# Attention of the last queries in pairs, and weight pieces, squares and evictions in another order

## The chip, the cores and the metric

The kernel runs on one Trainium2 chip, on 8 cores at once. Each core computes two of the sixteen batch entries; the cores exchange nothing. The metric is the device time in microseconds (us) of the slowest core, and the time of a kernel is the median of several executions.

## What is computed

One block of a vision tower. A state-space convolution makes the tokens h (192 rows of 512 per batch entry), then attention with 16 heads in 4 groups is added, then a router over 64 experts:

```python
K = 2.0 * jnp.einsum('chn,hnl->chl', C, V).real                       # h: tokens
qkv = jnp.einsum('bsh,ph->bsp', x, weight_qkv).reshape(b, s, NKV, GROUP)
scores = jnp.einsum('bsgqd,btgd->bgqst', q, k) * scale                # causal mask
attn = jax.nn.softmax(scores, axis=-1)
out = jnp.einsum('bgqst,btgd->bsgqd', attn, v)
return jnp.einsum('bse,he->bsh', out.reshape(b, s, NH * D), weight_proj)
...
logits = jnp.einsum('th,eh->te', flat, router_weight) + router_bias   # softmax, top 8
h = h + attention(layernorm(h)); h = h + ffn(layernorm(h))
```

## The kernel before

**Precision by parts.** Each operand of the large products is kept as a high and a low part in float16, and a product is three matmuls: high x high, low x high, high x low. A result in PSUM is evicted twice: ACT (ScalarE) writes the high part (`high_part`, L810), then DVE (VectorE) subtracts it and writes the low part (`low_part`, L1113). Weights arrive in float32 and are split the same way, in eleven pieces of rows for the q, k, v weights (`high_weights` L780, `low_weights` L1098) and eight of the output weights (`high_output_weights` L804, `low_output_weights` L1105). The scale of the output weights comes from sums of their squares, four of them made on ACT (L796) and four on DVE (L1092).

**Order on TensorE (PE).** First the token stage: small matmuls on 64x64 tiles (L464, L466), evicted by ACT (`store_sub`, L768), stored and loaded again by SP's DMA queue as token tiles H (`load_tokens`); SP then issues the four loads of output weights (L433). Then, from 52 us on, the projections `A0` of the first group for the first 128 queries of both batch entries, `values(0)`, the third token tile turned (`xx(2)`), `values(1)`, and `R0`, the projections of the last 64 queries. Then for each of four groups g: `scores(g)`; the projections of the next group (`project`, L542, 60 matmuls of 384 columns); output products of group g-1 (`output_group`, L608, 12 matmuls of 512 columns for each of three token tiles j); `turn_probs(g)`, transposes of the probabilities (L573, L578, L582); and four attention tasks `attend(g, t)`. Tasks t = 0 and 1 are the first 128 queries of the two batch entries: three matmuls of 512 columns each (L596). Tasks 2 and 3 are the last 64 queries of each: three times a matmul over the first 128 keys (L600, all 128 rows of the array) followed by one over the last 64 keys (L601, 64 rows), 256 columns each. In the groups 1 and 2, `output_group(g-1, 2)` stands between the two halves of the attention; in group 3 all three output groups stand ahead of `turn_probs`. After group 3 come its own output products and the router.

**Ring of results.** The PSUM results of these tasks take five banks in turn. `take(task)` waits until the task five places earlier is evicted (`free`, counted by DVE's low parts).

**Softmax of a group.** DVE masks the scores and takes maxima (`mask_max`, L1134, ending in L1138), ACT does the exponentials (L870), DVE the reciprocals (L1142), POOL (GpSimd) multiplies (L951 to L954) and so releases `turn_probs`. On DVE the low weights and squares stand in the code between these steps: piece 6 of the weights between the two maxima of group 0, three squares ahead of the reciprocals of group 0, piece 8 after task `("V", 2)`, which is `values(2)`, ahead of the evictions of group 0's attention. The order on every engine is the order in which the code is written; nothing is reordered by a scheduler.

## Time and profile before

| | us |
|---|---|
| median of 3 runs | 183.34 (182.52 to 199.92) |
| the profiled execution's own time | 182.41 |
| its span on the slowest core (core 2) | 180.3 |
| spans of the eight cores | 179.1 to 180.3 |

| engine | busy us | share of the span |
|---|---|---|
| PE, matmul | 155.8 | 86% |
| DVE | 135.8 | 75% |
| ACT | 114.5 | 63% |
| POOL | 54.5 | 30% |

All times below are us from the start of the span, or durations, on core 2 unless another core is named. Busy time is an average over stages; which engine ends last changes from stage to stage. In the timeline a row "x12" is twelve instructions of one form merged, and the bracket at its end is the idle time before the first of them and what ended it. Rows of matmuls carry modelled ends, so starts are compared.

### The profile page before, as it was taken

To read this page: it belongs to the slowest core of one execution; us is meant where nothing else is said; L and a number is where in the kernel's file an instruction comes from. 1 tells how busy PE (TensorE), PEld (TensorE's weight loads), DVE (VectorE), ACT (ScalarE), POOL (GpSimd) and SP (SyncE) were. 2 spreads that over 40 slices of the span, in tenths; PEclk is the share of its full clock that TensorE was granted. 3 is DMA by queue.
4 is the path that set the end of the run, shared out by engine and by line. 5 is a ranking of instruction groups with operands and counts; after the bars stand their busy time and mean duration, and the time that the engine had idled before them with its cause. 6 is when DMAs were issued, how large, how long until landed. Compare 5 with 4: busy or idle time off the path is not lost.

```text
span 180.3 us, 3671 instructions; the slowest of 8 cores (179.1 to 180.3 us)
## 1 busy us (share of the span) xinstructions
PE 155.8 (86%) x1359; PEld 101.0 (56%) x1359; DVE 135.8 (75%) x389; ACT 114.5 (63%) x260; POOL 54.5 (30%) x76
## 2 busy tenths in 40 slices
PE   0075959975999999997999999999999999999991
PEld 0022847765988568655356646476546564545760
DVE  2999999999689975999899595477756293537663
ACT  3079787997952178897786974279906297611350
POOL 2620289999220100086000620002500006201380
PEclk9999999998799999999999999999999999999999
DMA  5999991224432799100000000000000000000005
GB/s 81 297 297 334 306 341 62 46 51 90 81 61 34 225 267 367 80 0 0 0 4 0 0 0 4 0 4 0 4 0 0 0 4 0 0 0 0 4 0 175
DMA packets 9569, 14.50 MB, mean 80 GB/s; under 512 B 6928, under 2 KB 7440, under 8 KB 8528
## 3 DMA queue, kind: packets, MB, share of 16 engines
q1 hardware_dynamic: 9296, 14.01, 26.5%
q10 hardware_dynamic: 256, 0.26, 0.5%
q8 instruction: 11, 0.18, 0.5%
q14 instruction: 6, 0.05, 0.1%
HBM read 12.70 MB, written 1.57 MB: 79 GB/s over the span
## 4 chain that ended last, share of the span: by engine, by line
PE 44%; DVE 28%; POOL 10%; ACT 7%; DMA 4%; issue 4%; DVEq 0%; ACTq 0%; POOLq 0%
PE four L608 13%; PE four L542 11%; PE four L525 5%; DVE w_arena L1098 4%; ACT P L870 3%; DVE P L1134 2%; PE four L596 2%; POOL P L951 2%; PE four L601 2%; POOL P L953 2%; PE four L600 2%; DMA H<-ssm_out 2%; POOL cp_u L935 2%; PE four L573 2%; PE four L693 2%
## 5 line engine op out<-in xcount | busy, mean ns | idle before, releaser
L542 PE MATMUL four<-xT,w_arena 128*128 128x384 f16 (+2 forms) x300 | 40.2, 294 | 0.4 <-ACT xT L810 0.4
L542 PEld LDWEIGHTS four<-xT,w_arena 128*128 128x128 f16 x300 | 26.7, 98 | 12.9 <-DVE w_arena L1098 0.4
L608 PE MATMUL four<-wp_arena,oT 128*128 128x512 f16 x144 | 32.4, 379 | 0.0
L951 POOL TENSOR_TENSOR P<-P,rec 128x512 f32<-128x512 f32 x8 | 9.2, 1150 | 73.3 <-DVE rec L1142 73.3
L870 ACT ACTIVATE P<-P,nmx,alpha 128x128 f32<-128x128 f32 (+1 forms) x48 | 23.9, 498 | 3.2 <-DVE nmx L1138 3.0
L608 PEld LDWEIGHTS four<-wp_arena,oT 128*128 128x128 f16 x144 | 14.0, 98 | 15.7
L464 PE MATMUL four<-cosine,cp_re 64*64 64x64 f32 x192 | 15.3, 258 | 3.2 <-POOL cp_im L941 3.2
L464 PEld LDWEIGHTS four<-cosine,cp_re 64*64 64x64 f32 x192 | 13.6, 161 | 5.1 <-issue 2.2
L1098 DVE SCALAR_TENSOR_TENSOR w_arena<-w_arena,w_scale 128x1024 f16<-128x1024 f32 (+2 forms) x11 | 15.1, 1384 | 1.0 <-ACT w_arena L780 1.0
L1113 DVE SCALAR_TENSOR_TENSOR PT<-four,PT 128x512 f16<-128x512 f32 (+1 forms) x16 | 9.1, 618 | 8.8 <-ACT PT L810 8.8
L810 ACT ACTIVATE PT<-four 128x512 f16<-128x512 f32 (+1 forms) x16 | 7.7, 550 | 12.2 <-PE four L573 12.2
L466 PE MATMUL four<-phase,cp_im 64*64 64x64 f32 x192 | 15.1, 253 | 0.0
L810 ACT ACTIVATE oT<-four 128x512 f16<-128x512 f32 (+1 forms) x16 | 7.6, 490 | 10.5 <-PE four L601 10.4
L1113 DVE SCALAR_TENSOR_TENSOR oT<-four,oT 128x512 f16<-128x512 f32 (+1 forms) x16 | 8.3, 552 | 7.9 <-ACT oT L810 7.8
L466 PEld LDWEIGHTS four<-phase,cp_im 64*64 64x64 f32 x192 | 13.8, 168 | 0.0
L780 ACT ACTIVATE w_arena<-w_arena,w_scale 128x1024 f16<-128x1024 f32 (+2 forms) x11 | 13.1, 1221 | 0.9 <-ACT S L768 0.9
L935 POOL TENSOR_TENSOR cp_u<-xc,phase 128x512 f32<-128x512 f32 x6 | 9.9, 1649 | 10.9 <-DVE phase L1035 10.3
L945 POOL TENSOR_TENSOR rstd<-rstd,cst 128x1 f32<-128x1 f32 x6 | 3.6, 594 | 27.6 <-DVE rstd L1119 27.6
L1134 DVE CUSTOM_DVE_ANT_0 P<-four,cst 128x128 f32<-128x128 f32 (+1 forms) x48 | 11.8, 309 | 0.0
L810 ACT ACTIVATE qT<-four 128x256 f16<-128x256 f32 (+1 forms) x32 | 8.4, 322 | 4.5 <-PE four L542 4.5
L1113 DVE SCALAR_TENSOR_TENSOR qT<-four,qT 128x256 f16<-128x256 f32 (+1 forms) x32 | 9.5, 348 | 2.3 <-ACT qT L810 2.3
L525 PE MATMUL four<-kT,qT 128*128 128x128 f16 (+1 forms) x144 | 10.5, 228 | 0.7 <-DVE oT L1113 0.4
(179 smaller groups left out, 311.6 us busy)
## 6 DMA issues: line engine op xcount, KB each, us to landing
wp_arena<-in_wp SPq DMA_DIRECT2D x4, 1024.0 KB, 11.3
w_arena<-in_wq SPq DMA_DIRECT2D x3, 1280.0 KB, 21.4
w_arena<-in_wq SPq DMA_DIRECT2D x1, 2304.0 KB, 14.9
ssm_out<-S SPq DMA_DIRECT2D x10, 64.0 KB, 1.8
H<-ssm_out SPq DMA_DIRECT2D x4, 128.0 KB, 3.3
out<-z SPq DMA_DIRECT2D x2, 256.0 KB, 2.0
tab<-in_phase_constants SPq DMA_DIRECT2D x1, 384.0 KB, 6.4
par<-in_par SPq DMA_DIRECT2D x1, 336.0 KB, 4.6
```

Of the source, the lines that this page charges most:

```text
L464: pe.matmul(o, pair_at(cp_re[rows, n % CP_SLOTS], s).rearrange("p q r -> p (q r)"), pair_at(cosine[rows, sub(n), A_LEN:], s), start=True, ...
L466: mm = pe.matmul(o, pair_at(cp_im[rows, n % CP_SLOTS], s).rearrange("p q r -> p (q r)"), pair_at(phase[rows, sub(n), A_LEN:], s), start=Fa ...
L525: mm = pe.matmul(b, lhs_of(i, l), rhs_of(i, r), start=(i == 0 and c == 0), stop=(last and i == n - 1 and c == 2))
L542: mm = pe.matmul(b[:, 0:cols.stop - cols.start], w_parts[:, row, l, k, :], xT[:, r, k, cols], start=(l + r + k == 0), stop=(r == 1 and k = ...
L608: mm = pe.matmul(acc[j][:, :], oT[:, l, h, j * P:(j + 1) * P], wp[:, g * QPG + h, r, :], start=(g == 0 and h == 0 and c == 0), stop=(g == ...
L780: act.activation(w_parts[:, r0:r1, 0], w_f32[:, r0:r1], ACT.Copy, scale=w_scale[:, 0:1] if r0 < ROWS0 else w_scale[:, 1:2]).then_inc(w_hi, 1)
L810: ins = act.activation(out_, in_of(of(task)), ACT.Copy, scale=scale)
L870: e = act.activation(t, t, ACT.Exp, bias=nmx[:, b2, i:i + 1], scale=alpha[:, min(g, 1):min(g, 1) + 1], accum_out=sums[:, b2, i:i + 1])
L935: pool.tensor_tensor(cp_of(cp_u), x_of(0, n, xc), a_of(phase, n), ALU.mult)
L1098: dve.scalar_tensor_tensor(out=w_parts[:, r0:r1, 1], in0=w_f32[:, r0:r1], scalar=w_scale[:, 0:1] if r0 < ROWS0 else w_scale[:, 1:2], in1=w ...
L1113: ins = dve.scalar_tensor_tensor(out=to, in0=in_of(of(task)), scalar=s, in1=leading, op0=ALU.mult, op1=ALU.subtract)
L1134: ins = dve.tensor_tensor_reduce(o, s, m, 1.0, -3e38, ALU.add, ALU.max, mx[:, b2, c:c + 1])
```

## The change

It has six parts, all in order or grouping; apart from one weight piece that becomes two DVE instructions, every operation is still done with the same shape and on the same engine.

1. Attention of the last queries: the tasks 2 and 3 of a group are no longer done one after the other with full and half matmuls in turn. `attend_rest(g)` takes both banks, does the six matmuls over the first 128 keys for both, then the six over the last 64 keys, the two batch entries in turn.
2. `turn_probs` of group 3: the third output group of group 2 is cut in two. Two heads stand ahead of the transposes, the other two behind the wait for the second batch entry's probabilities and ahead of its transposes.
3. `project` does high x high, weight high x token low, weight low x token high, and waits for the low weights only ahead of the last.
4. Weight pieces on DVE: piece 6 goes behind both maxima of group 0; piece 8 goes from the end of group 0 to behind both maxima of group 1. Piece 0 is split into two instructions, the second behind the tokens' low parts.
5. Squares on DVE: 1 and 3 go between the two reciprocals of group 0, 5 and 7 behind the low parts of the projections 2 and 3 of group 1.
6. ACT evicts the first two token tiles ahead of the last `store_sub`.

```diff
@@ -370,12 +370,11 @@
...
-        SPLIT_AFTER = {("V", 0): ("rows", 5), ("T", 0, 3): ("rows", 7), ("V", 2): ("rows", 8),
+        SPLIT_AFTER = {("V", 0): ("rows", 5), ("T", 0, 3): ("rows", 7),
                        ("A", 2, 1): ("rows", 9), ("A", 2, 2): ("rows", 10), ("A", 3, 1): ("output", 4), ("A", 3, 2): ("output", 5)}
         SPLIT_BEFORE = {1: (0, 1), 2: (2, 3), 3: (6, 7)}
         ACT_SQUARES_AFTER = {("R0", 1): (0,), ("R0", QPG): (2,), ("A", 1, 2): (4,), ("A", 1, 3): (6,)}
-        DVE_SQUARES_BEFORE_REST = ((1,), (3, 5))
-        DVE_SQUARES_AFTER = {("A", 1, 2): (7,)}
+        DVE_SQUARES_AFTER = {("A", 1, 2): (5,), ("A", 1, 3): (7,)}
@@ -535,12 +534,14 @@
 
             def project(task, row, cols, x_task=None):
                 b = take(task)
-                for l, r in ((0, 0), (1, 0), (0, 1)):
-                    if x_task and (l, r) != (1, 0):
+                for l, r in ((0, 0), (0, 1), (1, 0)):
+                    if x_task and l == 0:
                         ready_part(r, x_task)
+                    if l:
+                        pe.wait_ge(w_split, row + 1)
                     for k in range(KT):
                         mm = pe.matmul(b[:, 0:cols.stop - cols.start], w_parts[:, row, l, k, :], xT[:, r, k, cols],
-                                       start=(l + r + k == 0), stop=(r == 1 and k == KT - 1))
+                                       start=(l + r + k == 0), stop=(l == 1 and k == KT - 1))
                 mm.then_inc(full, 1)
 
@@ -565,9 +566,12 @@
                                            lambda t, r: kT[:, r, b2, :])
                     mm.then_inc(full, 1)
 
-            def turn_probs(g):
+            def turn_probs(g, between=()):
                 for b2 in range(2):
                     pe.wait_ge(probs, 2 * g + b2 + 1)
+                    if b2 == 1:
+                        for j, heads in between:
+                            output_group(g - 1, j, heads)
                     b = take(("T", g, b2))
                     for h in range(QPG):
                         mm = pe.transpose(b[:, h * P:(h + 1) * P], P0[:, b2, h, :], ident)
@@ -585,21 +589,33 @@
             def attend(g, t):
 
                 b = take(("D", g, t))
-                turned = ("T", g, t if t < BATCH else 3)
                 v = slice(g * D, (g + 1) * D)
-                if g == 0 and t == BATCH:
+                for l, r in ((0, 0), (1, 0), (0, 1)):
+                    if (l, r) != (1, 0):
+                        ready_part(r, ("T", g, t))
+                    mm = pe.matmul(b[:, :], V[:, l, t, v], PT0[:, r, t, :, 0:S0], start=(l + r == 0), stop=(r == 1))
+                mm.then_inc(full, 1)
+
+            def attend_rest(g):
+
+
+                v = slice(g * D, (g + 1) * D)
+                to = [take(("D", g, BATCH + b2))[:, 0:QPG * S1] for b2 in range(BATCH)]
+                for b2 in range(BATCH):
+                    for l, r in ((0, 0), (1, 0), (0, 1)):
+                        if (l, r) != (1, 0):
+                            ready_part(r, ("T", g, 2))
+                        pe.matmul(to[b2], V[:, l, b2, v], PT0[:, r, b2, :, S0:SEQ], start=(l + r == 0), stop=False)
+                if g == 0:
                     ready(("V", 2))
                 for l, r in ((0, 0), (1, 0), (0, 1)):
                     if (l, r) != (1, 0):
-                        ready_part(r, turned)
-                    if t < BATCH:
-                        mm = pe.matmul(b[:, :], V[:, l, t, v], PT0[:, r, t, :, 0:S0], start=(l + r == 0), stop=(r == 1))
-                    else:
-                        b2 = t - BATCH
-                        half, o = slice(b2 * S1, (b2 + 1) * S1), b[:, 0:QPG * S1]
-                        pe.matmul(o, V[:, l, b2, v], PT0[:, r, b2, :, S0:SEQ], start=(l + r == 0), stop=False)
-                        mm = pe.matmul(o, V[half, l, TT - 1, v], PT1[half, r, :, :], start=False, stop=(r == 1))
-                mm.then_inc(full, 1)
+                        ready_part(r, ("T", g, 3))
+                    for b2 in range(BATCH):
+                        half = slice(b2 * S1, (b2 + 1) * S1)
+                        mm = pe.matmul(to[b2], V[half, l, TT - 1, v], PT1[half, r, :, :], start=False, stop=(r == 1))
+                        if r == 1:
+                            mm.then_inc(full, 1)
@@ -648,7 +664,7 @@
             bound(1)
 
             for j in range(QPG + 1):
-                pe.wait_ge(w_split, j + 1)
+                pe.wait_ge(w_hi, 1 + next(n for n, (r0, r1) in enumerate(W_PIECES) if r0 <= j < r1))
                 project(("A0", j), j, slice(0, 2 * P), ("XX", 1))
             pe.wait_ge(w_split, ROWS0)
             values(0)
@@ -660,24 +676,26 @@
                 scores(g)
                 if g < NKV - 1:
                     for j in range(QPG + 1):
-                        pe.wait_ge(w_split, row_end(g) + j + 1)
+                        pe.wait_ge(w_hi, 1 + next(n for n, (r0, r1) in enumerate(W_PIECES) if r0 <= row_end(g) + j < r1))
                         project(("A", g + 1, j), row_end(g) + j, slice(0, PT))
-                early = 2 if g < NKV - 1 else TT
+                early = TT - 1
                 if g == 1:
                     pe.wait_ge(router_centred, 1)
                 if g > 0:
                     ready(("D", g - 1, TT))
                     for j in range(early):
                         output_group(g - 1, j)
-                turn_probs(g)
+                    if g == NKV - 1:
+                        output_group(g - 1, TT - 1, range(QPG // 2))
+                turn_probs(g, [(TT - 1, range(QPG // 2, QPG))] if g == NKV - 1 else ())
                 if g == 0:
                     bound(2)
                     values(2)
-                for t in range(2 * BATCH):
-                    if g > 0 and t == BATCH:
-                        for j in range(early, TT):
-                            output_group(g - 1, j)
+                for t in range(BATCH):
                     attend(g, t)
+                if 0 < g < NKV - 1:
+                    output_group(g - 1, TT - 1)
+                attend_rest(g)
 
@@ -844,9 +862,9 @@
                 high_weights(n)
             store_sub(4)
             act.preload_act_table(ACT.Exp)
-            store_sub(5)
             for task in TASKS[0:2]:
                 high_part(task)
+            store_sub(5)
 
             def high_parts(tasks_):
                 for task in tasks_:
@@ -854,8 +872,8 @@
                     if task in SPLIT_AFTER:
                         kind, n = SPLIT_AFTER[task]
                         high_weights(n) if kind == "rows" else high_output_weights(n)
-                    if task == ("V", 1):
-                        high_weights(6)
+                    if task[0] == "V" and task[1] > 0:
+                        high_weights(4 + 2 * task[1])
                     for n in ACT_SQUARES_AFTER.get(task, ()):
                         square_output_weights(n)
                     if task == ("A", 1, QPG):
@@ -1092,8 +1110,8 @@
                 own(dve.scalar_tensor_tensor(out=squared, in0=wp_f32[:, h0:h1], scalar=1.0, in1=wp_f32[:, h0:h1],
                                              op0=ALU.mult, op1=ALU.mult, accum_out=wp_squares[:, n:n + 1]))
 
-            def low_weights(n):
-                r0, r1 = W_PIECES[n]
+            def low_weights(n, rows=None):
+                r0, r1 = rows or W_PIECES[n]
                 dve.wait_ge(w_hi, n + 1)
                 dve.scalar_tensor_tensor(out=w_parts[:, r0:r1, 1], in0=w_f32[:, r0:r1],
                                          scalar=w_scale[:, 0:1] if r0 < ROWS0 else w_scale[:, 1:2], in1=w_parts[:, r0:r1, 0],
@@ -1237,9 +1255,10 @@
             for j in range(BATCH):
                 centre_tokens(j)
             norm(1)
-            low_weights(0)
+            low_weights(0, (0, 1))
             for task in TASKS[0:2]:
                 low_part(task)
+            low_weights(0, (1, 2))
             low_weights(1)
             low_weights(2)
             scale(1)
@@ -1273,16 +1292,18 @@
             low_parts(TASKS[INDEX[("V", 0)]:INDEX[("S", 0, 0, 0)]])
             for g in range(NKV):
                 mask_max(g, 0)
+                mask_max(g, 1)
                 if g == 0:
                     low_weights(6)
-                mask_max(g, 1)
+                elif g == 1:
+                    low_weights(8)
                 for n in SPLIT_BEFORE.get(g, ()):
                     low_output_weights(n)
-                for b2 in range(2):
-                    if g == 0:
-                        for n in DVE_SQUARES_BEFORE_REST[b2]:
-                            square_output_weights(n)
-                    reciprocals(g, b2)
+                reciprocals(g, 0)
+                if g == 0:
+                    for n in (1, 3):
+                        square_output_weights(n)
+                reciprocals(g, 1)
                 low_parts(TASKS[INDEX[("S", g, 1, 1)] + 1:INDEX[("D", g, 2 * BATCH - 1)] + 1])
 
             def add_tile(j):
```

Three places, as the instructions stand on their engines, with the semaphores that each waits for. The first is PE, the attention of the last queries in group 2. PT is the turned probabilities, V the values. Before, the first six of twelve rows, which then come again:

```order
L600 MATMUL four<-PT,V 128x256 [waits part_hi,free]
L601 MATMUL four<-PT,V 128x256
L600 MATMUL four<-PT,V 128x256
L601 MATMUL four<-PT,V 128x256
L600 MATMUL four<-PT,V 128x256 [waits free]
L601 MATMUL four<-PT,V 128x256
```

Now, all of it (L608 is the old L600, L616 the old L601):

```order
L608 MATMUL four<-PT,V 128x256 [waits part_hi,free]
L608 MATMUL four<-PT,V 128x256
L608 MATMUL four<-PT,V 128x256 [waits free]
L608 MATMUL four<-PT,V 128x256 [waits part_hi]
L608 MATMUL four<-PT,V 128x256
L608 MATMUL four<-PT,V 128x256 [waits free]
L616 MATMUL four<-PT,V 128x256 [waits part_hi]
L616 MATMUL four<-PT,V 128x256 x3
L616 MATMUL four<-PT,V 128x256 [waits free]
L616 MATMUL four<-PT,V 128x256
```

Full and half matmuls took turns eleven times; now there is one change, in the middle.

The second is PE in group 3, from the third output group (oT, wp_arena: attention outputs and output weights) to the transposes of the probabilities P. Before:

```order
L608 MATMUL four<-wp_arena,oT 128x512 [waits wp_split]
L608 MATMUL four<-wp_arena,oT 128x512 x11
L573 MATMUL four<-cst,P 128x128 [waits free,probs]
L573 MATMUL four<-cst,P 128x128 x3
L573 MATMUL four<-cst,P 128x128 [waits free,probs]
```

Now (L624 is the old L608, L577 the old L573):

```order
L624 MATMUL four<-wp_arena,oT 128x512 [waits wp_split]
L624 MATMUL four<-wp_arena,oT 128x512 x5
L577 MATMUL four<-cst,P 128x128 [waits free,probs]
L577 MATMUL four<-cst,P 128x128 x3
L624 MATMUL four<-wp_arena,oT 128x512 [waits wp_split,probs]
L624 MATMUL four<-wp_arena,oT 128x512 x5
L577 MATMUL four<-cst,P 128x128 [waits free]
```

Six of the twelve output matmuls now carry the wait for the second probabilities, and stand behind it.

The third is DVE at the end of group 0: router weights centred, weight piece 8 (three rows of 512), and the low parts of the four attention outputs. Before:

```order
L1259 SCALAR_TENSOR_TENSOR rw_centred<-four,rw 128x256 [waits router_summed,dve1]
L1098 SCALAR_TENSOR_TENSOR w_arena<-w_arena,w_scale 128x3x512 [waits w_hi]
L1113 SCALAR_TENSOR_TENSOR oT<-four,oT 128x4x128 [waits part_hi] x2
L1113 SCALAR_TENSOR_TENSOR oT<-four,oT 128x4x64 [waits part_hi] x2
L1134 ISA P,mx<-four,cst 128x128 [waits full]
```

Now, there and further on, behind the second maximum of group 1:

```order
L1278 SCALAR_TENSOR_TENSOR rw_centred<-four,rw 128x256 [waits router_summed,dve1]
L1131 SCALAR_TENSOR_TENSOR oT<-four,oT 128x4x128 [waits part_hi] x2
L1131 SCALAR_TENSOR_TENSOR oT<-four,oT 128x4x64 [waits part_hi] x2
L1152 ISA P,mx<-four,cst 128x128 [waits full]
...
L1156 TENSOR_SCALAR nmx<-mx,minus_alpha 128x6 [waits free]
L1116 SCALAR_TENSOR_TENSOR w_arena<-w_arena,w_scale 128x3x512 [waits w_hi]
L1123 SCALAR_TENSOR_TENSOR wp_arena<-wp_arena,w_scale 128x2x512 [waits wp_hi] x2
L1160 RECIPROCAL rec<-sums 128x6 [waits exps] x2
```

The weight piece no longer stands ahead of the evictions; it stands ahead of group 1's output weights and reciprocals.

## Rows read from the trace of the kernel before

**Rows 1.** Span and mean granted TensorE clock, by core.
```profile
core 1: 179.1 us, clock 0.944
core 2: 180.3 us, clock 0.990
```
**Rows 2.** Busy time by stretch, core 2: start:end, length, busy of each engine (instructions), clock.
```profile
96.00:144.00 48.00, 48.00 (x299) 27.45 (x298) 29.85 (x88) 30.67 (x91) 7.87 (x12) 1.00 0.00 1
144.00:156.00 12.00, 11.66 (x81) 7.01 (x79) 7.21 (x33) 9.47 (x29) 3.94 (x6) 1.00 0.00 1
```
**Rows 3.** Timeline, PE, end of group 1's attention: start, us, engine, line, operation.
```profile
115.74 0.28 PE L601 MATMUL four<-PT,V 64*128 64x256 f16 x1
115.95 0.28 PE L600 MATMUL four<-PT,V 128*128 128x256 f16 x1
...
118.09 0.62 PE L525 MATMUL four<-kT,qT 128*128 128x128 f16 x8
```
**Rows 4.** Timeline, PE: projection runs of 256 and of 384 columns.
```profile
53.54 6.71 PE L542 MATMUL four<-xT,w_arena 128*128 128x256 f16 x59 [0.38 <-ACT xT L810]
...
95.13 9.91 PE L542 MATMUL four<-xT,w_arena 128*128 128x384 f16 x60
```
**Rows 5.** PE records in one us of the token stage, 64x64 tiles in alternate halves.
```profile
49.00:50.00 1.00, 1.00 (x35) 1.00 0.45 107
```
**Rows 6.** Timeline, first group's softmax, DVE, POOL and PE.
```profile
72.32 1.81 DVE L1098 SCALAR_TENSOR_TENSOR w_arena<-w_arena,w_scale 128x1536 f16<-128x1536 f32 x1
...
75.70 1.22 DVE L1092 SCALAR_TENSOR_TENSOR oT<-wp_arena 128x1024 f32<-128x1024 f32 x1
...
77.23 1.92 POOL L951 TENSOR_TENSOR P<-P,rec 128x512 f32<-128x512 f32 x1 [14.73 <-DVE rec L1142]
...
84.04 0.44 PE L573 MATMUL four<-cst,P 128*128 128x128 f32 x2 [1.23 <-POOL P L954]
```
**Rows 7.** Timeline, end of group 0: values, weight piece 8, evictions, scores.
```profile
88.74 0.69 DVE L1113 SCALAR_TENSOR_TENSOR V<-four,V 128x512 f16<-128x512 f32 x1 [0.22 <-ACT V L810]
...
90.89 1.81 DVE L1098 SCALAR_TENSOR_TENSOR w_arena<-w_arena,w_scale 128x1536 f16<-128x1536 f32 x1
...
92.61 1.95 DVE L1113 SCALAR_TENSOR_TENSOR oT<-four,oT 128x512 f16<-128x512 f32 x4
...
93.36 1.85 PE L525 MATMUL four<-kT,qT 128*128 128x192 f16 x23 [0.43 <-DVE oT L1113]
```
**Rows 8.** Timeline, group 3: last eviction, output groups, probabilities, turn.
```profile
143.92 0.42 DVE L1113 SCALAR_TENSOR_TENSOR oT<-four,oT 128x256 f16<-128x256 f32 x1 [0.86 <-ACT oT L810]
...
145.74 7.93 PE L608 MATMUL four<-wp_arena,oT 128*128 128x512 f16 x36
...
154.00 0.40 POOL L954 TENSOR_TENSOR P<-P,rec 128x128 f32<-128x128 f32 x1
...
154.45 0.66 PE L573 MATMUL four<-cst,P 128*128 128x128 f32 x4 [0.34 <-POOL P L954]
```
**Rows 9.** Timeline, core 2: last token copy, weight piece 0, evictions, loads, tile 2.
```profile
51.09 1.20 ACT L768 ACTIVATE S<-four 32x512 f32<-32x512 f32 x2 [1.69 <-PE four L466]
...
51.97 1.28 DVE L1098 SCALAR_TENSOR_TENSOR w_arena<-w_arena,w_scale 128x1024 f16<-128x1024 f32 x1
...
52.31 1.09 ACT L810 ACTIVATE xT<-four 128x512 f16<-128x512 f32 x2
...
57.87 3.21 SPq L433 DMA_DIRECT2D wp_arena<-in_wp  x4
...
60.78 0.68 DVE L1117 BATCH_NORM_STATS2 stat<-H 128x6 f32<-128x512 f32 x1
```
**Rows 10.** Clock of core 2 and of core 0, after a PE wait (last row, core 0).
```profile
44.00:45.00 1.00, 1.00 (x25) 1.00 (x24) 0.97 (x3) 1.00 (x3) 1.00 (x2) 0.50 0.11 17
...
44.00:45.00 1.00, 1.00 (x34) 0.93 (x29) 0.96 (x3) 1.00 (x3) 1.00 (x2) 1.00 0.44 76
...
PE four L464 <- POOL cp_im L941: 2.1, 1, 2.1
```

## The prediction

> **What bounds the kernel now.** I read the cores first. Their spans lie between 179.1 and 180.3 us and the slowest is core 2 [rows 1], whose timeline serves for everything below; its execution took 182.41 us, 2.1 around the span, and the median of the runs shown is 183.34. Then busy time by stretch: from 96 to 144 us PE has no idle time at all, and in 144 to 156 only 0.34 us of 12 [rows 2]. There each us taken from PE is a us of the span, if no new wait appears. Before that, in group 0, PE waits for others. It starts the second turn of probabilities at 84.04, after 1.23 us for POOL, while DVE goes from the weight piece at 72.32 through maxima and squares without a gap [rows 6]; and at 93.36 it waits for DVE's evictions, which stand behind weight piece 8 [rows 7]. So group 0 is DVE's, groups 1 and 2 are PE's, and group 3 is the softmax chain's: POOL ends the second probabilities at 154.40 and PE starts at 154.45 after a short wait [rows 8].
>
> **Attention of the last queries.** From the second matmul at 115.74 to the next task at 118.09 there are eleven starts in 2.35 us, so each of the twelve takes 0.214 us, the full ones and the half ones alike [rows 3]. The same 256 columns cost less where nothing alternates: 59 projection matmuls of 256 columns take 6.71 us, 0.114 each with their waits, and 60 of 384 columns take 9.91, 0.165 each, which makes 0.11 for 256 [rows 4]. So the alternation costs about 0.105 per matmul. Now six full ones take 6 x 0.108 = 0.65, two changes (in and out of the half ones) 0.21, and the six half ones an unknown time. From above they cost 0.108 each, 0.65, since each of them streams the same 256 columns. From below, two half tiles work at once and the six take 0.32. The nearest row is the token stage, where small tiles alternate between the row halves: 35 records in one us, 0.03 each for 64 columns of float32 [rows 5], while four float32 turns of 128 columns take 0.66 on the full array, 0.08 for 64 columns [rows 8]. That is overlap of two or more, less perfect once latencies are out of the 0.66, so I take 0.45. A task pair then takes 0.65 + 0.21 + 0.45 = 1.31 in place of 12 x 0.214 = 2.57: 1.25 saved in each group, between 1.05 and 1.4.
>
> The Trainium skill (TensorEngine Tiling (Array Packing), Key Properties) says that changing the tiling mode drains TensorE, and that different tiles load weights and multiply in parallel. By its second half the six take 0.32 and a group saves 1.4: the total would come out 0.6 lower than below. The measured 0.214 agrees with its first half.
>
> In groups 1 and 2 nothing else ends the stage, so I count 2 x 1.25 = 2.5. What is late next there: both tasks are now full together, so DVE's last low part ends 0.4 us later after the attention's end (one more eviction of 0.42 in a row [rows 8]), and the maxima start 0.4 later. PE has 9.75 us of projections and 5 of output products before it needs these probabilities, so this is covered.
>
> **End of group 0.** The values' low part ends at 88.74 + 0.69 = 89.43, then come factors, and at 90.89 piece 8 takes 1.81 before the four low parts of 1.95 [rows 7]; PE's second score task waits for the first of them until 93.36. Without piece 8 this start comes 1.81 earlier. PE must then be there: its half matmuls wait for the values' low part at 89.43, take 0.45, and with a change and the first score task (twelve of 128 columns, 12 x 0.055 = 0.66 at the rate of [rows 4]) PE is at the wait at about 90.7. The wait now ends at 93.36 - 1.81 = 91.55. PE's own 1.25 in this group is inside this, not on top. The two maxima one after the other, and the squares between the reciprocals, start POOL about 1 us earlier: the first reciprocal no longer waits for the 1.22 of square 1 [rows 6]. But all of DVE's work stays, so DVE reaches the evictions of the turned probabilities at the same time; PE's wait of 1.23 shortens to about 0.4, and from there PE waits for the bound of the output weights, so the values come only 0.2 to 0.3 earlier. Together 2.0, between 1.3 and 2.2.
>
> Piece 8 has to be paid later. Behind the second maximum of group 1 it ends 1.81 after it. The two maxima take 3.3 us after the last low part, so it is ready 5.1 us after that; PE wants it for the third projection, whose last pass is 5.2 us after the projections start, themselves 0.6 after that low part. A margin of 0.6: cost 0, and 0.3 at worst. Output weights and reciprocals of group 1 stand behind it, 1.8 later, ahead of which PE has 14.9 us of work against a softmax of 10: covered.
>
> **Group 3.** This part goes the other way. Before, PE's 36 output matmuls from 145.74 (7.8 us) and the first turn (0.44) end just before the probabilities of 154.40 [rows 8]. Now only 30 stand ahead (6.5 us). PE waits about 0.5 for the first and 1.7 for the second probabilities, and only then does the other six, 6 x 0.216 = 1.3 us, ahead of the second turn. The maxima also start 0.4 later after the scores, since the pair of evictions is late (one more like the 0.42 at 143.92 [rows 8]). The second turn thus comes 1.3 + 0.4 = 1.7 later than before, measured from the start of the scores. Against it stand the pair's 1.25 and 0.1 of a wait for the first turn's low part that is gone. Net loss 0.35.
>
> **Early part.** Weights and tokens in the new order let PE start `A0` about 0.6 earlier, but DVE has the same work plus one instruction between its first weight piece at 51.97 and tile 2's statistics at 60.78 [rows 9], and the third token tile hangs on these: 0 gained. ACT's last token copy (51.09, 1.20 long) moves behind the two evictions (52.31, 1.09 long) [rows 9]. It ends 1.7 later here, and up to 2.8 on cores where it stood earlier; so do its store, the load of tile 2 and the four weight loads of SP's queue behind it (issued at 57.87, when tile 2 had landed). Tile 2 is used at 60.78: 2.9 us of cover. The squares read the output weights from 68.7 on. I charge 0.1 for the extra instruction and this.
>
> **Sum.** 2.0 + 2.5 - 0.35 - 0.1 = 4.05, and 182.41 - 4.05 = 178.4 us; after group 3 nothing changes.
>
> **Rivals.**
> Half tiles don't overlap and even alternating halves costs 0.214: then only the six full ones gain, 0.53 a group. Groups 1, 2 and 3 lose 0.72 each: 180.6. Against it speaks the 0.03 of the token stage. 0.08.
> Group 0 gives less, or tile 2 is late: squares and POOL's multiplies hold each other up (POOL's 512 elements took 1.92 us at 77.23, beside a square [rows 6]), and DVE gives back up to 0.7; or the last copy eats more than its cover on one of the eight cores, up to 1 us. 179.5. 0.20.
> The clock falls in group 3. PE now waits twice, 0.5 and 1.7 us. After a wait of 2.1 us core 2's granted clock was 0.50, that is 1.2 GHz; core 0 had the same wait and stayed at 1.00, 2.4 GHz [rows 10]. Core 2's mean of 0.990 is 3.6 us at half clock; that much here costs 1.8: 180.2. 0.14. The Trainium skill (TensorE: Matmul & The Clock Gate, What's actually happening) has the throttled clock as the default that activity releases.
> The same fall, but long, is the case on the slower side. Core 1's mean of 0.944 is 20 us at half clock in all [rows 1]. From the second turn to the router lie about 10 us of PE work (six output matmuls 1.3, turns 1.3, attention 2.6, 24 output matmuls 5.2). At half clock all the way they cost 10 us more, against the 4 gained: 188.4. It takes 8.1 us at half clock to lose the gain. 0.03.
> The forecast, 178.4 with its own range of 177.5 to 179.2: 0.55.
>
> **Range and chances.** The range of 8 in 10 takes the low end of the forecast, 177.4, and reaches up to the short fall of the clock, 180.8. About 2% (3.65 us) is what a measurement of this kernel can tell from no change; the forecast lies 0.4 beyond it by this execution, and more by the median. So most of the forecast and a part of the second rival are faster: 0.57. Within 2%: 0.40. Slower by more: 0.03.
>
> **What would show it.** The last queries' matmuls: twelve in 1.2 to 1.5 us, with one step in the middle. Group 1's projections starting at about 93.1, in place of 95.13, and no wait inside them. In group 3 a PE wait of about 1.7 us for POOL ahead of six output matmuls. PE's stretch of groups 1 and 2 shorter by 2.5 and without idle time. Tile 2's statistics without a wait for a DMA. I am wrong if the half tiles take 0.2 each, if the six matmuls stand ahead of the wait after all, if PE's clock is below 1.00 after group 3's waits, or if a projection waits for piece 8.

## The result, and the profile after

The changed kernel takes 178.15 us (median of four runs, 177.99 to 178.39), where the forecast was 178.4 in a range of 177.4 to 180.8. Against the kernel before, the ratio is 0.974, with a 95% interval of 0.970 to 0.978: it is faster by a little more than 2%. Two of the four executions of the kernel before (199.92 and 202.21 us) fell in a slow state, and the medians and ratios from here on leave such executions out. The profiled execution took 178.39 us, 4.02 less than the profiled one of before (182.41). Cores 0 and 5 are its slowest, at 176.2 us; core 0's timeline is read below. Its span and mean clock, answering to [rows 1]:

```profile
core 0: 176.2 us, clock 0.945
```

The page's busy row of PE: 151.5 us in place of 155.8, with as many matmuls. The engine does the same work in less time.

```profile
PE 151.5 (86%) x1359; PEld 100.3 (57%) x1359; DVE 136.2 (77%) x390; ACT 114.3 (65%) x260; POOL 55.5 (31%) x76
```

**A table by stage** tells more than the totals. Each row runs from one start on PE to the next, read from the timeline of each core; the median over the eight cores stands here. The cores agree within 0.04 us in all stages but the first and the end of group 0, where they agree within 0.13; in the first they spread over 0.7 us.

| stage, from start to start on PE | before | after | gain | forecast |
|---|---|---|---|---|
| router sum to group 1's projections | 20.47 | 20.56 | -0.09 | -0.1 |
| to group 2's projections (end of group 0) | 22.67 | 20.73 | 1.94 | 2.0 |
| to group 2's scores (group 1's end) | 22.96 | 21.59 | 1.37 | 1.25 |
| to group 3's scores (group 2's end) | 25.31 | 23.93 | 1.38 | 1.25 |
| to group 3's own output products | 16.05 | 16.49 | -0.44 | -0.35 |

The gains add up to 4.16 us, the forecasts to 4.05.

PE's timeline at the end of group 2's attention. [rows 3], of group 1 in the kernel before, had eleven single starts in 2.35 us there:

```profile
137.76 0.82 PE L608 MATMUL four<-PT,V 128*128 128x256 f16 x6
138.51 0.50 PE L616 MATMUL four<-PT,V 64*128 64x256 f16 x6
138.94 2.50 PE L524 MATMUL four<-kT,qT 128*128 128x128 f16 x36
```

Six full matmuls from 137.76 to 138.51, six half ones to 138.94: twelve in 1.18 us. Before, they took 2.55 in group 1 (115.54 to 118.09), the 2.57 of the prediction. The end of group 0, on PE (against [rows 7]):

```profile
82.43 1.31 PE L577 MATMUL four<-cst,P 128*128 128x128 f32 x8
...
85.09 0.38 PE L503 MATMUL four<-nrm,cst 128*128 128x1 f32 x2 [0.69 <-DVE nrm L1082]
85.34 2.75 PE L524 MATMUL four<-w_arena,xT 128*128 128x512 f16 x12
...
90.40 0.84 PE L524 MATMUL four<-kT,qT 128*128 128x128 f16 x12
91.64 1.94 PE L524 MATMUL four<-kT,qT 128*128 128x192 f16 x24 [0.39 <-DVE oT L1131]
93.41 3.90 PE L543 MATMUL four<-xT,w_arena 128*128 128x384 f16 x23
```

and on DVE, where the evictions now start at 90.90, at which weight piece 8 stood before, and piece 8 comes at 96.07:

```profile
90.90 1.94 DVE L1131 SCALAR_TENSOR_TENSOR oT<-four,oT 128x512 f16<-128x512 f32 x4
...
96.07 1.81 DVE L1116 SCALAR_TENSOR_TENSOR w_arena<-w_arena,w_scale 128x1536 f16<-128x1536 f32 x1
```

No projection waits for piece 8. Busy time by stretch from 96 to 139 us has PE at 43.00 of 43, as [rows 2] had it at 48.00 of 48:

```profile
96.00:139.00 43.00, 43.00 (x279) 25.22 (x277) 29.92 (x74) 28.22 (x83) 8.81 (x12) 1.00 0.00 1
```

Group 3 on PE, against [rows 8]: 30 output matmuls, a wait of 0.20, a turn, a wait of 1.51, and the other six ahead of the second turn at 151.60. That is 12.66 us after the scores (138.94), where it was 11.05 before. The granted clock stays at 1.00, 2.4 GHz, in this stage on all eight cores.

```profile
141.28 6.64 PE L624 MATMUL four<-wp_arena,oT 128*128 128x512 f16 x30
148.12 0.66 PE L577 MATMUL four<-cst,P 128*128 128x128 f32 x4 [0.20 <-POOL P L972]
150.29 1.47 PE L624 MATMUL four<-wp_arena,oT 128*128 128x512 f16 x6 [1.51 <-POOL P L972]
151.60 0.60 PE L577 MATMUL four<-cst,P 128*128 128x128 f32 x4
...
155.43 3.84 PE L624 MATMUL four<-wp_arena,oT 128*128 128x512 f16 x17
```

### The profile page after: what moved, and what is told of

Read it like the earlier page. It is cut to its first block, busy times and chain, and to the rows that moved or that the text cites. A ratio compares the mean times of both kernels' runs of the same rounds, so it can differ in the third digit from the quotient of the medians.

```text
span 176.2 us, 3668 instructions; the slowest of 8 cores (174.7 to 176.2 us)
## 1 busy us (share of the span) xinstructions
PE 151.5 (86%) x1359; PEld 100.3 (57%) x1359; DVE 136.2 (77%) x390; ACT 114.3 (65%) x260; POOL 55.5 (31%) x76
## 4 chain that ended last, share of the span: by engine, by line
PE 48%; DVE 29%; ACT 9%; issue 5%; DMA 4%; POOL 2%; DVEq 0%; ACTq 0%
PE four L624 14%; PE four L543 11%; PE four L524 5%; DVE w_arena L1116 3%; ACT P L888 3%; PE four L463 3%; DVE P L1152 2%; DVE qT L1131 2%; PE four L465 2%; DVE oT L1110 2%; PE four L483 2%; DMA H<-ssm_out 2%; DVE ev L1047 2%; PE four L596 2%; PE four L711 2%
## 5 line engine op out<-in xcount | busy, mean ns | idle before, releaser
L624 PE MATMUL four<-wp_arena,oT 128*128 128x512 f16 x144 | 32.6, 379 | 1.5 <-POOL P L972 1.5
L624 PEld LDWEIGHTS four<-wp_arena,oT 128*128 128x128 f16 x144 | 13.9, 98 | 17.3 <-POOL P L972 1.8
L1116 DVE SCALAR_TENSOR_TENSOR w_arena<-w_arena,w_scale 128x1024 f16<-128x1024 f32 (+2 forms) x12 | 16.0, 1346 | 0.8 <-ACT w_arena L798 0.8
L483 PE MATMUL four<-tab,turned_rates 32*128 32x384 bf16 x60 | 9.2, 471 | 2.4 <-ACT decay L840 1.2
```

Of the source, the lines that this page charges most:

```text
L483: mm = pe.matmul(to[q][:, 0:QN], turned_rates[rows, which, k, :], length[rows, t, :], start=(j == 0), stop=(j == len(tables_) - 1))
L624: mm = pe.matmul(acc[j][:, :], oT[:, l, h, j * P:(j + 1) * P], wp[:, g * QPG + h, r, :], start=(g == 0 and h == 0 and c == 0), stop=(g == ...
L1116: dve.scalar_tensor_tensor(out=w_parts[:, r0:r1, 1], in0=w_f32[:, r0:r1], scalar=w_scale[:, 0:1] if r0 < ROWS0 else w_scale[:, 1:2], in1=w ...
```

## The experiments

The verdicts below go by the stages of the table, since a total is that of the slowest of eight cores, and in the first stage single cores come up to 2.3 us late for a reason that is told at the end. "Group 0", "1", "2" and "3" are the last four rows of the table. Each median is of two executions or more, and the ratio is to the kernel before on the same chip at the same time. That took 182.51 us beside the first set (unpaired, six_ahead, all_ahead, piece8_back) and 182.45 beside the second (pair_alone, halves_in_series, early_undone, squares_undone); beside the last set (one_half, piece8_back_busy, ahead_split, one_wait) its median was 185.03, with a lowest of 182.49, so the ratios of that set come out more than 1% too low.

| kernel | median us | ratio, 95% interval | group 0 | 1 | 2 | 3 |
|---|---|---|---|---|---|---|
| changed | 178.15 | 0.974, 0.970 to 0.978 | 20.73 | 21.59 | 23.93 | 16.49 |
| unpaired | 183.44 | 1.004, 1.001 to 1.007 | 21.75 | 22.97 | 25.30 | 17.30 |
| one_half | 179.80 | 0.977, 0.969 to 0.986 | 20.73 | 21.92 | 24.26 | 16.71 |
| halves_in_series | 179.81 | 0.984, 0.978 to 0.989 | 20.73 | 21.60 | 23.94 | 16.50 |
| pair_alone | 180.38 | 0.989, 0.987 to 0.992 | 22.67 | 21.59 | 23.93 | 15.24 |
| piece8_back | 181.17 | 0.993, 0.991 to 0.995 | 22.45 | 21.59 | 23.93 | 16.50 |
| piece8_back_busy | 180.96 | 0.981, 0.971 to 0.991 | 22.46 | 21.59 | 23.93 | 16.49 |
| squares_undone | 178.74 | 0.980, 0.978 to 0.982 | 21.04 | 21.59 | 23.93 | 16.50 |
| early_undone | 178.94 | 0.981, 0.978 to 0.983 | 20.78 | 21.59 | 23.93 | 16.49 |
| one_wait | 181.48 | 0.983, 0.973 to 0.992 | 20.76 | 21.59 | 23.93 | 16.97 |
| six_ahead | 177.13 | 0.970, 0.969 to 0.972 | 20.73 | 21.59 | 23.93 | 15.24 |
| all_ahead | 178.62 | 0.979, 0.972 to 0.986 | 20.73 | 21.59 | 23.93 | 15.24 |
| ahead_split | 177.50 | 0.962, 0.954 to 0.970 | 20.73 | 21.59 | 23.93 | 14.55 |

For pair_alone, piece8_back and one_wait the stage of the wait in question (groups 0 and 1, or 3) is that of the three cores on which the clock stayed; the other five are told of with the clock.

### What pairing is worth

```diff
-                to = [take(("D", g, BATCH + b2))[:, 0:QPG * S1] for b2 in range(BATCH)]
...
+                for b2 in range(BATCH):
+                    b = take(("D", g, BATCH + b2))
...
+                        pe.matmul(o, V[:, l, b2, v], PT0[:, r, b2, :, S0:SEQ], start=(l + r == 0), stop=False)
+                        mm = pe.matmul(o, V[half, l, TT - 1, v], PT1[half, r, :, :], start=False, stop=(r == 1))
```

> The changed kernel with one part undone: each of the last queries' two tasks again runs its six matmuls full, half, full, half, one task after the other. The theory (the pairing is worth a stage each): from the first to the last of the twelve matmuls 2.5 us in place of 1.19, so groups 1 and 2 get 2 x 1.37 = 2.7 us longer and group 3 1.3; in group 0 the time lies inside a wait of PE and costs 0 to 0.3. Total 178.15 + 4.0 = about 182.2 (181.8 to 182.6), which is nearly the time before, and all other edits together are then worth next to nothing in groups 1 to 3. Rival one (the gain in groups 1 and 2 is from DVE's new order, not from PE's matmuls): less than 1 us slower. Rival two (the alternation costs only once): about 180.

The total is 183.44, above the range; the four stages add up to 4.6 longer, and in the profiled execution the slowest core had also come 0.8 late out of the first stage. Groups 1 and 2 came out 1.38 and 1.37 longer: the whole gain there is PE's, and rival one falls, as does rival two. Group 0 missed the expectation, which had 0 to 0.3, and the prediction's "inside this, not on top": it got 1.02 longer. PE does not wait for DVE's eviction at all here, all 36 score matmuls follow each other (timeline, PE, core 7):

```profile
92.52 2.50 PE L524 MATMUL four<-kT,qT 128*128 128x128 f16 x36
94.86 2.44 PE L543 MATMUL four<-xT,w_arena 128*128 128x384 f16 x14
```

Group 3 got 0.81 longer, not 1.3: the pair's 1.37, less 0.30 since the second turn comes 12.36 us after the scores and not 12.66, less 0.26 of a wait ahead of the full matmuls that only the pair has (it takes both result banks first, and the second of these comes free with DVE's eviction of turned probabilities).

The reverse, the kernel before with `attend_rest` alone (all output groups and all of DVE's order as before):

```diff
-                for t in range(2 * BATCH):
-                    if g > 0 and t == BATCH:
-                        for j in range(early, TT):
-                            output_group(g - 1, j)
+                for t in range(BATCH):
                     attend(g, t)
+                if g > 0:
+                    for j in range(early, TT):
+                        output_group(g - 1, j)
+                attend_rest(g)
```

> The kernel before with the pairing of the last queries' matmuls alone. By the stages measured so far: groups 1 and 2 get 2 x 1.37 = 2.7 us shorter; group 3, where all 36 output matmuls stand ahead of the turns, 1.37 less 0.3 for the pair of evictions that now comes late, 1.1; group 0 nothing, since DVE's eviction behind weight piece 8 ends it. If that were all: 182.54 - 3.8 = 178.7. But PE then comes to the second score task of group 0 a full 1.0 us earlier and waits there some 1.5 to 2.1 us, and behind the kernel with piece 8 put back the granted clock fell after such a wait and cost 1.2 us. So the theory with the clock: 179.0 to 180.0. Rival (pairing is worth less without the other edits): above 180.5.

Group 1 (where the clock stayed) gains 1.37, group 2 1.38, group 3 0.81, group 0 nothing, and PE waits 2.12 us for the eviction. The total, 180.38, lies between the range of the theory with the clock and the 180.5 of the rival; the stages say which it is. From group 1's projections to group 2's scores five of the eight cores take 45.8 to 45.9 us, more than in the kernel before (45.63), and the other three 44.26. On core 3 the granted clock is 0.50 from 94 to 96 us, and the 24 matmuls and those behind them take longer (timeline, PE):

```profile
92.99 2.84 PE L525 MATMUL four<-kT,qT 128*128 128x192 f16 x24 [2.13 <-DVE oT L1126]
95.62 1.78 PE L542 MATMUL four<-xT,w_arena 128*128 128x384 f16 x5
```

Together the two runs give a square for group 0: neither 22.67; pairing alone 22.67; all but the pairing 21.75; both 20.73. **Neither half alone is worth 1.94: the other edits together give 0.92, pairing alone gives nothing, and on top of them it gives 1.02.** How much of the 0.92 is piece 8's move, without the pairing, no run shows; with it, putting piece 8 back costs 1.72 (below).

### How the half matmuls overlap

```diff
-                for l, r in ((0, 0), (1, 0), (0, 1)):
-                    if (l, r) != (1, 0):
-                        ready_part(r, ("T", g, 3))
-                    for b2 in range(BATCH):
+                for b2 in range(BATCH):
+                    for l, r in ((0, 0), (1, 0), (0, 1)):
+                        if (l, r) != (1, 0):
+                            ready_part(r, ("T", g, 3))
```

> The changed kernel with another order of the six half matmuls: three of the first row half, then three of the second, in place of turn and turn about. The theory (matmuls on different row halves work at the same time, two on the same half don't): the six take about 0.6 to 0.65 us from the first start to the next task in place of 0.43, and groups 1, 2 and 3 get 0.2 longer each, total 178.15 + 0.6 = 178.7. Rival one (a half matmul is short by itself, whatever stands beside it): no change, 178.1. Rival two (each change between the halves costs, and series avoids it): faster, 177.6 to 177.9.

The stages are the same within 0.01, so the theory as written (turn and turn about is needed) falls; the total, 179.81, is above all three forecasts, and in the profiled execution (180.64) one core was 2.1 us late from the first stage. Yet the starts come in pairs. Three short stretches of PE's timeline, core 1, show how many half matmuls have started by 114.19, 114.33 and 114.43:

```profile
114.18 0.29 PE L616 MATMUL four<-PT,V 64*128 64x256 f16 x2
114.18 0.40 PE L616 MATMUL four<-PT,V 64*128 64x256 f16 x4
114.18 0.51 PE L616 MATMUL four<-PT,V 64*128 64x256 f16 x6
```

Two at a time, 0.11 us apart, although three of one half are issued before the first of the other. Either the halves work side by side whatever the order of issue, or a half matmul is short by itself. So all six were put on one half:

```diff
-                        half = slice(b2 * S1, (b2 + 1) * S1)
+                        half = slice(0, S1)
```

> The changed kernel with all six half matmuls on the same row half. What it leaves out: the second sequence's last keys (the first's stand in their place), the sizes are the same. It tells apart two readings of the six starts in pairs 0.11 us apart, which the series order did not change. Theory one (two row halves work side by side, each with its own queue, so the order does not matter): on one half the six can't overlap, take 6 x 0.108 + 0.1 = 0.75 in place of 0.43, and groups 1, 2 and 3 get 0.32 longer each: the stage from group 2's to group 3's scores 24.26 in place of 23.94, total 178.15 + 1.0 = 179.1. Theory two (a half matmul is short by itself): stage 23.94, total 178.2.

Groups 1 and 2 take 0.33 longer, as theory one had it, group 3 only 0.22. The total, 179.80, is 0.7 above the forecast one. The timeline (PE, core 1):

```profile
114.49 0.82 PE L616 MATMUL four<-PT,V 64*128 64x256 f16 x6
115.25 0.93 PE L524 MATMUL four<-kT,qT 128*128 128x128 f16 x13
```

The six take 0.76, one by one, against 0.43 on two halves. The overlap is real and complete: three steps of 0.11 and 0.1 for the change back.

### Piece 8, and the clock behind a wait

```diff
+                    if task == ("V", 2):
+                        low_weights(8)
...
-                elif g == 1:
-                    low_weights(8)
```

> The changed kernel with one part undone: DVE's low part of weight piece 8 (1.81 us) stands again behind the values' low part of group 0, ahead of the evictions that PE's second score task waits for. The theory: PE's wait at the end of group 0 (0.39 us for an eviction) grows by 1.81, less what the pair's own time leaves free, and group 2's projections start 1.8 us later, at about 95.2 on the slowest core; total 179.9 (179.6 to 180.2). Rival (the gain in group 0 comes from the pairing and from squares and maxima, piece 8 was hidden): below 178.6.

The eviction wait grew from 0.39 to 2.12 us, the 1.73 of the piece. But the total rose by 3.0 to 181.17, not by 1.8. The timeline and the windows of PE, core 6:

```profile
92.70 2.39 PE L524 MATMUL four<-kT,qT 128*128 128x192 f16 x24 [2.12 <-DVE oT L1131]
94.88 2.45 PE L543 MATMUL four<-xT,w_arena 128*128 128x384 f16 x7
```

```profile
92.00:94.00 2.00, 1.30 (x19) 1.00 0.00 0
94.00:96.00 2.00, 2.00 (x13) 0.51 0.00 0
96.00:98.00 2.00, 2.00 (x10) 0.64 0.00 0
```

Seven projection matmuls in 2.45 us, 0.35 each where 0.165 is usual, at a granted clock of 0.5, the 1.2 GHz level. Five of eight cores show it, and take 45.5 to 45.7 us from group 1's projections to group 2's scores; the other three take 44.0 to 44.3, and the changed kernel 42.32. To see whether the wait does it, PE was kept at work in it:

```diff
-                    for h in range(QPG):
+                    for h in (list(range(QPG)) * 3 if (g, b2) == (1, 0) else range(QPG)):
```

> The kernel with weight piece 8 put back at the end of group 0, and its first score task of group 1 done three times over (the same numbers again), so that PE works 1.3 us of the 2.1 that it waited. That kernel was 3.0 us slower than the changed one, where the later eviction explains 1.75. Theory (the rest is the granted clock, which fell on five of eight cores after the wait): the clock stays, all cores take 44.0 to 44.1 us from group 1's projections to group 2's scores... that is 42.32 + 1.75, and the total is 179.9 (179.7 to 180.2) though PE has more work. Rival (the rest is something else, as weights that come late): total stays at 181.2.

With 24 more matmuls in the wait, all eight cores take 44.0 to 44.1 us, and the clock stays (timeline, PE, core 6):

```profile
90.00 2.18 PE L524 MATMUL four<-kT,qT 128*128 128x128 f16 x36
92.96 1.94 PE L524 MATMUL four<-kT,qT 128*128 128x192 f16 x24 [0.77 <-DVE oT L1131]
94.73 4.55 PE L543 MATMUL four<-xT,w_arena 128*128 128x384 f16 x27
```

The total (180.19 to 181.03, where 179.7 to 180.2 was expected) says little, since the kernel before beside it varied by 2.7 us. The stages do not vary so: there is more work on PE, and they take up to 1.7 us less.

The same was asked of group 3, where the forecast had a rival on the clock:

```diff
-                    pe.wait_ge(probs, 2 * g + b2 + 1)
+                    pe.wait_ge(probs, 2 * g + (2 if g == NKV - 1 else b2 + 1))
```

> The changed kernel with group 3's two waits made one: PE waits for both probabilities before the first turn, some 2.2 us in a row in place of 0.20 and 1.51 with a turn of 0.44 between. The same work stands before and behind. Theory (a wait of over 2 us lets the granted clock fall, one of 1.5 did not): the turn moved behind the wait costs 0.44, the fall 1.3 to 1.9 on most cores, total 180.1 (179.6 to 180.6). Rival (the clock does not fall in this stage, whatever the wait): 178.6.

One wait of 2.37 us. Group 3 takes 16.97 us on three cores, 0.48 more for the turn that now stands behind it, and 18.5 to 18.7 on five. Timeline and windows of PE, core 1:

```profile
151.62 0.65 PE L577 MATMUL four<-cst,P 128*128 128x128 f32 x4 [2.37 <-POOL P L972]
152.11 2.60 PE L624 MATMUL four<-wp_arena,oT 128*128 128x512 f16 x6
154.50 1.06 PE L577 MATMUL four<-cst,P 128*128 128x128 f32 x4
```

```profile
151.00:153.00 2.00, 1.38 (x7) 0.82 0.00 0
153.00:155.00 2.00, 2.00 (x8) 0.50 0.00 0
```

The rival was a real mechanism at about its forecast price (1.8; measured 1.5 to 1.7), which the changed kernel escapes. Whether the turn between its waits or their shorter length keeps it away, the two runs do not separate. The total, 181.48, is above the theory's range; in the profiled execution the two slowest cores had also been 0.8 us late from the first stage.

### The two small parts

Maxima and squares of group 0 as before:

```diff
                 mask_max(g, 0)
-                mask_max(g, 1)
                 if g == 0:
                     low_weights(6)
+                mask_max(g, 1)
...
+                if g == 0:
+                    square_output_weights(1)
                 reciprocals(g, 0)
                 if g == 0:
-                    for n in (1, 3):
+                    for n in (3, 5):
```

> The changed kernel with DVE's order inside group 0's softmax as before: weight piece 6 between the two maxima, one square ahead of the first reciprocal and two between the reciprocals. The theory: POOL gets the first reciprocal 1.2 us later and PE waits again for the second probabilities, 1.0 to 1.3 us; the wait of 0.69 for the bound of the output weights goes, since DVE does the same work before it; then the values start 0.2 to 0.5 later, the wait for the eviction (0.39) takes it up, total 178.1 to 178.5. Rival (POOL's probabilities bound group 0): 1.0 slower or more.

Group 0 is 0.31 longer; PE waits 1.33 us for the second probabilities again and no longer for the bound. The work of DVE is the same and only its order moves: a wait of 1.33 stands where one of 0.69 stood (timeline, PE, core 2).

```profile
84.16 0.66 PE L577 MATMUL four<-cst,P 128*128 128x128 f32 x4 [1.33 <-POOL P L972]
```

The expectation said that the eviction wait of 0.39 would take this up; it stayed 0.40, since DVE's evictions moved along. The total, 178.74, is 0.24 above the range.

The token copy and weight piece 0 as before:

```diff
+            store_sub(5)
             for task in TASKS[0:2]:
                 high_part(task)
-            store_sub(5)
...
-            low_weights(0, (0, 1))
+            low_weights(0)
             for task in TASKS[0:2]:
                 low_part(task)
-            low_weights(0, (1, 2))
```

> The changed kernel with two early edits undone: the last token copy of ACT stands ahead of the two token evictions again, and DVE's first weight piece is whole again. The theory (PE starts its first projection later, but DVE's work up to the third token tile is the same and sets the time): the first projection of group 0 starts 0.5 to 0.7 us later, group 1's projections at the same time within 0.1, total 178.1 to 178.3. Rival one (the first projections count): 0.5 slower. Rival two (the late last copy costs something now): up to 0.3 faster.

The total, 178.94, is above the range. The first projection is at the same place on six of eight cores (1.03 us behind the start of the router sum), not 0.5 to 0.7 later, but group 1's projections come 0.23 later (20.79 against 20.56 in the median). Inside, PE waits for the tokens' low part, which the new order of the passes wants second and not third (timeline, PE, core 1):

```profile
65.89 0.39 PE L543 MATMUL four<-xT,w_arena 128*128 128x128 f16 x4
66.75 3.30 PE L543 MATMUL four<-xT,w_arena 128*128 128x128 f16 x56 [0.48 <-DVE xT L1131]
```

So the early edits of DVE and ACT gain 0.23, and the rest of the change loses some 0.3 there. The wait of 0.48 points at the order of the passes; no run undoes it alone. The later copy has its own price on single cores. In the changed kernel core 2 waits 0.21 us for token tile 2 and core 5 0.63 (timeline, DVE, core 5):

```profile
61.10 0.69 DVE L1135 BATCH_NORM_STATS2 stat<-H 128x6 f32<-128x512 f32 x1 [0.63 <-DMA H<-ssm_out]
```

Core 5 needs 21.07 us for the stage, 0.5 above the median, and is one of the two slowest cores. With the copy back in its place, no core waits for the tile, and none takes over 20.79.

### A faster order of group 3

```diff
                     if b2 == 1:
                         for j, heads in between:
                             output_group(g - 1, j, heads)
+                    pe.wait_ge(probs, 2 * g + b2 + 1)
```

(and the same wait taken from the loop's first line)

> The changed kernel with one wait moved: in group 3 the last six output matmuls (two heads of tile 2) stand ahead of PE's wait for the second probabilities and no longer behind it. The theory (group 3's stage ends with the softmax chain of DVE and POOL, so what stands between the second probabilities and their turn is on the path): the wait of 1.51 us shrinks to about 0.2, the second turn starts at once, 1.3 us earlier, total about 176.9 (176.6 to 177.2), faster than both kernels. Rival (what PE does behind the turn, the evictions of DVE and ACT, ends the stage, or the clock falls): total 177.8 to 178.4, no change.

> The changed kernel with group 3's order of before: all 36 output matmuls of group 2 stand ahead of both turns of the probabilities. The theory: PE does the 36 without a wait, then turns the first probabilities 1.3 us later than now, which nobody waits for, and the second when they are there; total as with six of them between the turns, about 177.0 (176.7 to 177.3). Rival (the later first turn holds up its evictions on DVE and ACT, which stand ahead of those of the second): 0.3 to 0.8 above the kernel with the six between.

Both take 15.24 us in group 3 on all cores, 1.25 less than the changed kernel. The first kernel's total, 177.13, is in its range. There (timeline, PE, core 2) the wait for the second probabilities is down to 0.22:

```profile
148.34 0.66 PE L577 MATMUL four<-cst,P 128*128 128x128 f32 x4 [0.20 <-POOL P L972]
148.83 1.46 PE L624 MATMUL four<-wp_arena,oT 128*128 128x512 f16 x6
150.51 0.66 PE L577 MATMUL four<-cst,P 128*128 128x128 f32 x4 [0.22 <-POOL P L972]
```

The second (its edit is `output_group(g - 1, TT - 1)` whole ahead of `turn_probs(g)`) waits 0.64 behind the first turn. Nobody waits for the first turn alone, so its rival falls. Its total, 178.62, is above the range, with executions at 177.6 and 177.8 and at 179.4 and 179.6; in the profiled one, of 179.6, a single core was 2.3 us late from the first stage.

What ends PE's wait then is POOL behind the second reciprocal. In the last kernel DVE takes its largest multiply:

```diff
+                if g == NKV - 1:
+                    dve.wait_ge(recips, 2 * g + 2)
+                    dve.tensor_tensor(P0[:, 1], P0[:, 1], rec[:, 1, 0:QPG].unsqueeze(2).broadcast_to([P, QPG, S0]),
+                                      ALU.mult).then_inc(p0_made, 1)
```

> The changed kernel with all 36 output matmuls of group 2 ahead of group 3's turns, and DVE, idle there, multiplies the 512 elements of the second sequence's probabilities by the reciprocal while POOL does the other 256 and 128. With the 36 ahead PE still waited 0.64 us for POOL's last multiply. Theory (POOL's chain of 2.04 us behind the second reciprocal ends the stage): the wait goes, the second turn starts at once, group 3 takes 14.6 us from its scores in place of 15.24 and 16.49, total 176.5 (176.2 to 176.8), the fastest of all. Rival (DVE and POOL hold each other up when both multiply, as POOL's 512 elements took 1.92 us beside a square): DVE's takes over 1.3 us, group 3 15.2 or more, total 177.1 or more.

Group 3 takes 14.55 us, as forecast; the total, 177.50, is above the expected 176.2 to 176.8. DVE's multiply took 0.69 (timelines of PE, DVE and POOL, core 1), and PE goes from the 36 to both turns with no wait:

```profile
139.97 7.93 PE L630 MATMUL four<-wp_arena,oT 128*128 128x512 f16 x36
147.74 1.04 PE L581 MATMUL four<-cst,P 128*128 128x128 f32 x8
...
151.74 0.50 PE L622 MATMUL four<-PT,V 64*128 64x256 f16 x6
```

```profile
146.91 0.69 DVE L1316 TENSOR_TENSOR P<-P,rec 128x512 f32<-128x512 f32 x1
```

```profile
145.78 0.61 POOL L978 TENSOR_TENSOR P<-P,rec 128x256 f32<-128x256 f32 x1
...
146.95 1.12 POOL L978 TENSOR_TENSOR P<-P,rec 128x256 f32<-128x256 f32 x1 [0.20 <-DVE rec L1167]
```

POOL did pay: the same 256 elements took 1.12 us beside DVE's and 0.61 alone. The Trainium skill (SBUF — State Buffer, SBUF: two separate sides) says that DVE with two inputs from SBUF and GpSimd hold a shared port pair in turn, one instruction at a time. POOL's extra 0.51 us beside a DVE multiply of 0.69 is in line with that. The rival had DVE pay for this; it was POOL that paid, and PE did not have to wait for it. This kernel is faster than the kernel before, at 0.962 beside that set's 185.03 and with a shortest execution of 176.21 us. From six_ahead (median 177.13) its total of 177.50 does not separate it; the stage does, by 0.69 us.

## What the prediction had right, and the steps that failed

The total was off by 0.25 us from the median, and the stages' sum by 0.11. Two steps failed. In size it was the term for the six half matmuls, taken at 0.45 us and measured at 0.33, so that groups 1 and 2 gained 1.37 each and not 1.25. In mechanism it was the overlap at the end of group 0, "PE's own 1.25 in this group is inside this, not on top": the runs show 1.02 of that stage's 1.94 as the pairing's (unpaired), and none of it without the other edits (pair_alone). That the sum came so near is in part luck, as the terms of group 3 and of group 0 were too favourable by 0.15 and those of groups 1 and 2 too small by 0.25. Step by step:

- **Twelve matmuls, 1.31 forecast, 1.18 measured.** The two changes (0.21) and the full ones (0.65) were right: 0.75 up to the first half one and 0.1 at the end. The term that was mis-sized is the six half ones, taken at 0.45: three pairs, 0.33. The doubt about perfect overlap that the token stage's 0.03 left was not borne out. The Trainium skill (TensorEngine Tiling (Array Packing), Key Properties), by which the forecast had 1.4 a group, was nearer than my middle between the rows.
- **Groups 1 and 2 have no other bound: right.** 43.00 of 43 us busy, and the later maxima and piece 8 stayed covered.
- **End of group 0, 2.0 forecast, 1.94 measured: right in size, not in its parts.** The evictions started at 90.90, where piece 8 had stood at 90.89, and ended PE's wait as forecast. But PE was put at that wait at 90.7 and came at 91.25, since its full matmuls ran until 89.97 and the half ones could not start at 89.43. So it waited 0.39 and not 0.85. By the prediction's own numbers the kernel without the pairing would have lost 0.4 here; it lost 1.02. The wait for POOL went wholly (1.23, forecast 0.4 left) and became 0.69 for the bound; the values came 0.21 earlier after group 1's projections, as forecast.
- **Group 3, loss of 0.35 forecast, 0.44 measured.** PE's two waits were 0.20 and 1.51, forecast 0.5 and 1.7. The turn came 1.61 later (forecast 1.7), the pair gave 1.37; the 0.1 of a wait that should have gone was instead 0.2 more, since the full matmuls now wait for both banks. The experiments give the six matmuls behind the wait 1.25 of loss and the pair 0.81 of gain.
- **Early part, -0.1 forecast, -0.09 measured, but not by the forecast way.** The first projection started 0.28 earlier in the median, not 0.6. The split and the late copy gain 0.23 and something else loses 0.3. The step "2.9 us of cover" for token tile 2 failed on core 5, which waited 0.63, and on core 2, by 0.21. That rival was right in kind on two cores and small.
- **The rivals.** Half tiles that don't overlap: refuted by one_half. The clock in group 3: it stayed in the changed kernel with waits of 0.20 and 1.51; one_wait shows it falling, on five of eight cores, for 1.5 to 1.7. The long fall was seen nowhere in group 3. The Trainium skill (TensorE: Matmul & The Clock Gate, What's actually happening) has the throttle released by activity; the 24 matmuls in a wait, which kept the clock at 1.00 and gave back 1.4 to 1.7 us, agree.

## What to carry to other kernels

Group matmuls of one tiling shape: each change between full and half tiles cost 0.1 us, as much as the 256-column matmul itself, and half tiles on both row halves ran two at a time in both orders tried. An edit that shortens PE ahead of a wait was worth nothing alone here, and on five cores it cost time, since the clock fell behind a wait that grew to 2.1 us; look for its partner, the edit that shortens what is waited for. Where a softmax chain ends a stage, put every product that doesn't need it ahead of its wait, and give the idle engine a share of its last step.

## What the hardware showed that I had not expected

- A wait can cost more than its length. After waits of 2.12 us (two kernels) and 2.37 us (one) the granted clock fell on five of eight cores each time, for 1.4 to 1.7 us more; waits of 1.51 to 1.53 in group 3 left it at 1.00 on all cores of all eight kernels that have them. The length alone does not decide, as the next point but one shows.
- The order of half matmuls does not matter: three on one row half issued ahead of three on the other still start in pairs. How the engine does it no run shows.
- **The late single cores are the clock too.** In four of the eleven profiles with the whole early order of the changed kernel (all_ahead, halves_in_series, one_half, ahead_split), one core ran its first projections slowly and was 2.1 to 2.3 us late from there. On each of the four PE had waited 1.28 to 1.48 us ahead of the token transposes, and its granted clock then stood at 0.50 from 52 to 58 us. Timeline and windows of PE, halves_in_series, core 7 (60 matmuls in 8.7 us for 7.0):

```profile
50.38 0.66 PE L532 MATMUL four<-cst,xn 128*128 128x128 f32 x4 [1.48 <-DVE xn L1139]
...
54.22 8.69 PE L543 MATMUL four<-xT,w_arena 128*128 128x256 f16 x60
```

```profile
52.00:54.00 2.00, 2.00 (x12) 0.50 0.10 16
...
56.00:58.00 2.00, 2.00 (x11) 0.50 0.20 33
```

Three more cores (unpaired 7, one_wait 1 and 7) had a shorter fall at that place, behind waits of 1.02 to 1.29, and were 0.8 late. Other cores waited up to 1.31 there and kept the clock. **Still open** is what makes the difference.

This spreads the totals of these kernels by 2 us. A late single core is not new with the change: in 8 of the 29 executions of the kernel before beside the three sets, a single core's span is 2.3 to 3.4 us above the median core, at a mean clock of 0.951 to 0.960, as on the four late cores here (0.954 to 0.960). Of those executions only spans and clocks are on record, so the place of the fall is not shown for them.
